# Attention head outputs: the two halves summed by VectorE straight from the PSUM bank instead of by GpSimd from two copies

## The edit

ScalarE copies only the lower half of the bank (partitions 64 to 127) to SBUF. VectorE then adds that copy to the upper half, which it reads from the bank, and writes the sum for each head into its half of `oT_sum`. It does so at the start of its slot, ahead of the four maskings. GpSimd's addition is gone. TensorE's wait for the bank is now on the sum and no longer on the copy. ScalarE's copy waits for the sum of the head before, VectorE's sum for GpSimd's low part of the pair before.

```diff
-        oT_parts = [sb(f"oT_part{i}", [P, ROWS], F32) for i in (HI, LO)]
+        oT_lower = sb("oT_lower", [P, ROWS], F32)
...
-                def output_sum(j):
-                    pool.wait_ge(oT_copied, 2 * j + 2)
-                    if j > 0:
-                        pool.wait_ge(oT_lo, j)
-                    nc.gpsimd.tensor_tensor(oT_sum[:], oT_parts[HI][:], oT_parts[LO][:], ALU.add).then_inc(oT_summed, 1)
-
...
-                    elif exists(j - 1):
-                        output_sum(j - 1)
...
                 def copy_output(h):
-                    if h % 2 == 0 and h >= 2:
-                        act.wait_ge(oT_summed, h // 2)
                     act.wait_ge(oT_done, h + 1)
-                    at = slice(h % 2 * HEAD, (h % 2 + 1) * HEAD)
-                    nc.scalar.activation(oT_parts[HI][at], oT_ps[0:HEAD], ACT.Copy)
-                    nc.scalar.activation(oT_parts[LO][at], oT_ps[HEAD:P], ACT.Copy).then_inc(oT_copied, 1)
+                    if h > 0:
+                        act.wait_ge(oT_summed, h)
+                    nc.scalar.activation(oT_lower[HEAD:P], oT_ps[HEAD:P], ACT.Copy).then_inc(oT_copied, 1)
...
-                    act.wait_ge(oT_summed, j + 1)
+                    act.wait_ge(oT_summed, 2 * j + 2)
...
+                def sum_output(h):
+                    at = slice(h % 2 * HEAD, (h % 2 + 1) * HEAD)
+                    dve.wait_ge(oT_copied, h + 1)
+                    if h >= 2:
+                        dve.wait_ge(oT_lo, h // 2)
+                    nc.vector.tensor_tensor(oT_sum[at], oT_ps[0:HEAD], oT_lower[HEAD:P], ALU.add).then_inc(oT_summed, 1)
+
...
+                    if is_head(h - 2):
+                        sum_output(h - 2)
                     if exists(j + 1):
                         for n in range(4):
                             mask_scores(j + 1, a, n)
...
                         if h > 0:
-                            pe.wait_ge(oT_copied, h)
+                            pe.wait_ge(oT_summed, h)
```

## The program it belongs to

```python
q, k, v = split_heads(x @ Wq), split_heads(x @ Wk), split_heads(x @ Wv)
sim = jnp.einsum('bhid,bhjd->bhij', q, k) * scale
sim = jnp.where(adjacency_mask[:, None, :, :], sim, neg)
attn = jax.nn.softmax(sim, axis=-1)
out = jnp.einsum('bhij,bhjd->bhid', attn, v)
out = out.transpose(0, 2, 1, 3).reshape(x.shape[0], x.shape[1], INNER)
return out @ Wo + bo
...
h = jnp.maximum(_layernorm(x, axis=-1), 0.0)
x = x + _L0_gnn_ref(h, adj, ...)
h = jnp.maximum(_layernorm(x, axis=-1), 0.0)
x = x + _L1_gnn_ref(h, adj, ...)
```

## The kernel as it stood

| | before |
|---|---|
| median time (lowest to highest) | 3965.68 us (3965.41 to 3967.11) |
| the profiled execution: its time, its span | 3967.17 us, 3965.4 us |
| TensorE matmul busy | 3678.5 us, 93% |
| VectorE busy | 2549.6 us, 64% |
| ScalarE busy | 2585.8 us, 65% |
| GpSimd busy | 2242.3 us, 57% |
| window 900 to 1800 us (in L1): PE, DVE, ACT, POOL busy | 839.7, 699.2, 742.4, 623.8 us of 900 |
| L494 and L495, copies of a half, 64x512, ScalarE | 256 each, median 590 and 594 ns |
| L412, the addition, 128x512, GpSimd | 128, median 1292 ns |

### Profiler output for the unedited kernel

The page is one execution under the profiler, slowest core; times in us unless marked ns, Lnnn a source line. Parts: engine busy times, 40 slices in busy tenths (PEclk is TensorE's granted clock), DMA queues, the critical chain, the costliest instruction groups (busy, mean ns, idle before and its releaser), DMA issues. The chain is left out here.

```text
span 3965.4 us, 61382 instructions
## 1 busy us (share of the span) xinstructions
PE 3678.5 (93%) x21540; PEld 3007.5 (76%) x21540; DVE 2549.6 (64%) x5812; ACT 2585.8 (65%) x5267; POOL 2242.3 (57%) x2321
## 2 busy tenths in 40 slices
PE   7999995999999999995999999999999996999998
PEld 5777774777777777774888888888888885777776
DVE  7888874777777777773444444444444443788886
ACT  6888884888888888882444444444444442788886
POOL 6777765777776776751333333334333333777774
PEclk9999997999999999997999999999999998999999
DMA  2111112000001001002000000000000001111110
GB/s 63 57 57 46 49 33 73 22 25 23 30 25 33 20 25 33 12 17 88 9 19 20 19 19 19 20 19 30 27 20 19 19 11 56 36 44 51 57 49 33
DMA packets 143243, 131.38 MB, mean 33 GB/s; under 512 B 6256, under 2 KB 141552, under 8 KB 142960
## 3 DMA queue, kind: packets, MB, share of 16 engines
q1 hardware_dynamic: 142960, 127.56, 10.1%
HBM read 93.99 MB, written 33.55 MB: 32 GB/s over the span
## 5 line engine op out<-in xcount | busy, mean ns | idle before, releaser
L656 DVE TENSOR_TENSOR L_pT<-L_pT_ps,L_pT 128x512 fp32r<-128x512 f32 x1024 | 705.1, 689 | 312.5 <-ACT L_pT L519 312.5
L404 POOL TENSOR_SCALAR L_probs<-L_probs,L_row_recip 128x512 f32<-128x512 f32 x1024 | 699.4, 697 | 249.8 <-DVE L_row_recip L650 245.5
L510 ACT ACTIVATE L_probs<-L_probs,L_row_shift 128x512 f32<-128x512 f32 x1024 | 733.3, 717 | 146.8 <-DVE L_row_shift L641 131.3
L1236 POOL TENSOR_TENSOR L_a<-L_a_full,L_a 128x512 fp32r<-128x512 f32 x256 | 335.8, 1312 | 816.1 <-ACT L_a_full L1286 815.9
L850 PE MATMUL L_oT_ps<-L_pT,L_v_sb 128*128 128x512 f32 x2048 | 697.4, 422 | 75.2 <-ACT L_oT_part L495 67.5
L519 ACT ACTIVATE L_pT<-L_pT_ps 128x512 fp32r<-128x512 f32 x1024 | 607.9, 594 | 116.3 <-PE L_pT_ps L833 112.3
L641 DVE CUSTOM_DVE_ANT_0 L_probs<-L_scores_ps,L_mask 128x512 f32<-128x512 f32 x1024 | 647.2, 685 | 3.0 <-PE L_scores_ps L814 2.9
L833 PEld LDWEIGHTS L_pT_ps<-L_ident,L_probs 128*128 128x128 f32 x4096 | 505.6, 140 | 179.2 <-DVE L_pT L656 38.3
L833 PE MATMUL L_pT_ps<-L_ident,L_probs 128*128 128x128 f32 x4096 | 616.2, 273 | 23.7 <-DVE L_pT L656 13.8
L1284 ACT ACTIVATE L_a<-L_a_full 128x512 fp32r<-128x512 f32 x256 | 161.9, 632 | 665.5 <-DVE L_a_full L1400 665.3
L850 PEld LDWEIGHTS L_oT_ps<-L_pT,L_v_sb 128*128 128x128 f32 x2048 | 328.3, 190 | 165.2 <-ACT L_oT_part L495 111.6
(11 more groups left out here) (143 smaller groups left out, 5930.3 us busy)
## 6 DMA issues: line engine op xcount, KB each, us to landing
L_x_sb<-x SPq DMA_DIRECT2D x64, 512.0 KB, 4.1
L_res<-x SPq DMA_DIRECT2D x64, 512.0 KB, 3.9
x<-L_res SPq DMA_DIRECT2D x48, 512.0 KB, 2.9
L_adj_sb<-adj SPq DMA_DIRECT2D x48, 256.0 KB, 5.0
out<-L_res SPq DMA_DIRECT2D x16, 512.0 KB, 3.0
L_adj_sb<-adj_t SPq DMA_DIRECT2D x16, 256.0 KB, 4.4
L_probs<-L_qkv SPq DMA_DIRECT2D x2, 768.0 KB, 6.8
L_probs<-L_qkv SPq DMA_DIRECT2D x1, 1536.0 KB, 8.7
```

The costliest lines, as they stand in the source:

```text
L404: nc.gpsimd.tensor_scalar(part, part, row_recip[:, h % 4, q:q + 1], 1.0, ALU.mult, ALU.mult,).then_inc(probs_ready, 1)
L510: nc.scalar.activation(part, part, ACT.Exp, bias=row_shift[:, h % 4, q:q + 1], scale=-1.0, accum_out=row_sum[:, h % 4, q:q + 1],).then_inc ...
L656: nc.vector.tensor_tensor(pT[LO][:, t], pT_ps[:, t % 2], exact(pT[HI][:, t]), ALU.subtract).then_inc(pT_lo, 1)
L1236: nc.gpsimd.tensor_tensor(a_sb[LO][:, t], a_full[:, t], exact(a_sb[HI][:, t]), ALU.subtract).then_inc(tanh_lo, 1)
```

## Timing with the edit

The kernel now needs 3.7% more time.

| | before | after |
|---|---|---|
| median time (lowest to highest) | 3966.39 us (3965.41 to 3967.76) | 4114.53 us (4111.37 to 4115.06) |
| ratio, 95% interval | | 1.0372 (1.0354 to 1.0390) |
| TensorE matmul busy; mean granted clock, as a share of full speed | 3678.5 us; 0.980 | 3729.1 us; 0.978 |
| VectorE busy | 2549.6 us | 2719.5 us |
| ScalarE busy | 2585.8 us | 2433.1 us |

The kernel became 148 us slower, and all three attention layers pay: 148.1 / 256 = 0.58 us per head on average, and the interval between heads grew by 0.56 to 0.59 us in each layer. ScalarE and GpSimd do 153 and 168 us less, VectorE 170 us more. TensorE's matmuls are the same 21540; why their busy time rose by 51 us was not tried.

What follows compares the result with a forecast made beforehand. TensorE's waits for the output bank at head boundaries were taken to set the pace. A later bank (40 to 90 us) plus later maskings (30 us) gave +70 to +120 us, likeliest +85: 4050 us, range 3990 to 4115.

Steps and rivals of the forecast that it cites:

- two terms: At the head boundary: TensorE getting the output bank later, 40 to 90 us, plus later maskings in other heads, 30 us.
- the larger effect: VectorE's first masking and ScalarE's exponentials move back by up to 0.69 us; charged 150 x 0.2 = 30 us.
- what counts is the hand-over between heads, and not how busy each engine is: At the head boundary, the output bank's release time sets TensorE's pace, not engines' total work; it waited 67.5 us.
- the forecast's rival: ScalarE's order alone paces the head: 0.59 us less in each of 256 heads, near 3930 us; faster 0.08.
- TensorE gets the bank 0.35 to 0.85 us later at 106 boundaries: At head boundaries, TensorE waits for VectorE's sum, queued behind its last split of the probabilities: 40 to 90 us.
- the later masking costs another 0.2 us in the heads not limited by the bank: First masking and exponential start later behind the sum, delaying the head's end: 150 x 0.2 = 30 us.
- the sum takes 0.69 us of VectorE: Behind VectorE's last split, the sum takes about 0.69 us, estimated from that split, which also reads PSUM.

## Review

### Why the direction was right and the size too small

The change made the kernel 148 us slower (3966.4 to 4114.5 us) where 85 us were forecast; the measured time lies within 0.5 us of the end of the range given, 3990 to 4115 us. That it is still inside is luck: two terms were added that overlap, the larger effect was charged at a third of its price, and 57 us were not foreseen at all. The main cause is the place of VectorE's sum: it stands ahead of the first masking of a head, in 244 of the 256 heads, and ScalarE's exponentials, and through them the rest of the head, wait for that masking. An addition of the same length put into the kernel before at that place, with the bank freed as early as ever, cost 92 us of the 148. The other 57 us come from the sum's operands, which start at other partitions than those of its neighbours: with all of them at partition 0 the changed kernel took 4056.7 us.

**That what counts is the hand-over between heads, and not how busy each engine is: right.** An addition on zeros, put on VectorE in the kernel before, cost 112 us ahead of the four maskings of a head and 25 us behind them. ScalarE lost 153 us of work, GpSimd 168 us, and the kernel gained nothing from it, so the forecast's rival, that ScalarE's order alone paces the head and the time falls to near 3930 us, did not come true: the change with all operands of the sum starting at partition 0 took 4056.7 us, and the kernel before, with both copies and GpSimd's addition kept and a like addition put on VectorE that TensorE waits for, took 4053.6 us.

**That TensorE gets the bank 0.35 to 0.85 us later at 106 boundaries, as the leading term of 40 to 90 us: true of the wait, wrong as the leading term.** TensorE's wait for the bank did grow, from 67.5 to 131.4 us. With nearly that delay (0.11 us less per head) put into the kernel before and no work added, the time rose by 44 us. But with the addition already ahead of the masking, making TensorE wait for it too added nothing (4057.8 us without, 4053.6 us with). So a head that was late through its exponentials was not made later by the bank. The two prices had been added; they overlap.

**That the later masking costs another 0.2 us in the heads not limited by the bank, 30 us: the step that was mis-sized.** It acts in all 244 heads with a sum ahead of their maskings, whether the bank was their limit or not, and costs 92 us by itself. The sign was in the profile before: VectorE's first masking was followed within 0.04 us by ScalarE's first exponential, which had been waiting. After the change that wait is there in 256 heads instead of 148, and came to 482.7 instead of 131.3 us.

**That the sum takes 0.69 us of VectorE: right as a duration, too little as a delay.** The sum lasted 0.68 us. What it moved the masking back by is another number, read from start to start: the sum started 0.722 us behind its predecessor and the masking 0.714 us behind the sum, where the masking had stood 0.608 us behind that predecessor, so 0.83 us (medians). In these traces VectorE otherwise starts such an instruction 0.08 us before the end of the one in front; at both borders of this sum it did not. With like operands the two intervals are 0.608 and 0.598 us, so the borders lose 0.11 and 0.12 us, and 0.23 us x 244 = 56 us. With the lower half copied to partitions 0 to 63, so that both inputs start at partition 0, the time fell by 29 us; with the output of the odd heads at partition 0 as well (over the even heads' sums, so for the time alone), by 58 us. Moving one input of the put-in addition from partition 0 to 64 raised the time from 4057.8 to 4107.7 us.

The Trainium skill has this rule on its page "VectorE: DVE Perf Modes", section "Two Vector instructions with no wait between them": an instruction is held when an input or the output starts in another group of 32 partitions than the last one in the same memory did, and "A held instruction starts only when every earlier Vector instruction has finished." The runs here agree, for inputs and for outputs apart, at starts of 0 and 64, the only ones compared. The sum also waits for semaphores, and those do not change it: with the same waits and everything at partition 0 the intervals are 0.61 to 0.62 and 0.60 to 0.61 us. What a held border costs here is the 0.11 to 0.12 us above.

The runs fit one line. An eighth of the sum, the addition put into the kernel before, and the whole sum moved the masking back by 0.36, 0.60 and 0.83 us and cost 0.13, 0.38 and 0.61 us per head (32, 92 and 148 us over 244). Each pays all but 0.22 to 0.23 us. The other kernels with work ahead of the maskings, worked out the same way, leave 0.22 to 0.25 us. Why that much is free was not tried.

### What to carry to other kernels

Before moving work to an engine with idle time, find what stands behind it in that engine's order and who waits for that: here a delay of 0.60 us ahead of an instruction for which another engine was already waiting cost 0.38 us in every round, and an addition as long cost 0.10 us a few instructions later. Price the new instruction from start to start, not by its duration, and keep inputs and output at the partitions at which its neighbours' start. Two delays at the same hand-over can overlap, as they did here; add them only if they lie one behind the other.

### What the runs showed of the hardware that was not expected

- VectorE overlaps the end of one instruction with the start of the next by about 0.08 us (0.60 us from start to start at a duration of 0.67), and does not when an input or the output starts at partition 64 instead of its neighbour's 0: 0.71 to 0.72 us from start to start. One such instruction between ordinary ones loses 0.23 us, about as much as a 64x64 sum lasts by itself (0.217 us).
- A 64x512 fp32 addition with both inputs in SBUF took 669 to 1356 ns, median 725; with one input in PSUM it took 668 to 683 ns. The kernel with the first took 4079.1 us, with the second 4057.8 us. In 128 of the 129 instances longer than 700 ns a GpSimd instruction started while they ran, but so it did in 42 of the 127 shorter ones; no run takes GpSimd away, so its part in this is not shown.
